# A quantised transformer layer on one core: integer blocks turned by DMA, products of ones on TensorE

## What was changed

- **Turning.** Blocks 2 to 7 are no longer turned by TensorE and copied by VectorE. SyncE issues a transposing DMA for each, from SBUF to SBUF; the integers of blocks 0 and 1 are turned as before. The transfer reads 128 partitions where the rows fill 125, so GpSimd clears the rest early, during the attention (`clear_rows`).
- **Products of ones.** TensorE multiplies ones by ones, 512 columns a product, with results that nobody reads: 9 before the attention, 22 at its end, 8 behind the product that spreads the first range, 20 ahead of and 8 behind the one that spreads the second.
- **First integers.** ScalarE rounds block 1; VectorE did. VectorE makes the first layer's scale and bias after the turned blocks 0 and 1 are copied, not before the integers.
- **Last range.** The range of the last batch is taken in two reductions, one for each tile of 125 rows.

```diff
@@ -90,6 +90,13 @@
 
+def repeat_ones(pe, bank, ones, count):
+
+    for _ in range(count):
+        pe.matmul(bank.rearrange("p (a n) -> p a n", n=P), ones,
+                  ones.rearrange("p (a n) -> p a n", a=1).broadcast_to([P, 4, P]), start=True, stop=True)
+
+
 STAGES = 5
...
@@ -438,6 +446,19 @@
 
+            def clear_rows(half_of):
+
+                if half_of == 0:
+                    pool.wait_ge(s_pre_ev, 8)
+                    pool.wait_ge(s_wq, 3)
+                else:
+                    pool.wait_ge(s_ints, 2)
+                tiles = n2_rows[96:P, half_of * half:(half_of + 1) * half, :]\
+                    .rearrange("p (i s t) d -> p i s (t d)", s=2, t=2)
+                pool.wait_ge(s_part3[0], half_of + 2)
+                pool.memset(tiles[:, 1 - half_of:4 - half_of, 1, :], 0.0).then_inc(s_clear, 1)
+                pool.wait_ge(s_clear, half_of + 1)
+
             def third_part(b, side):
@@ -453,10 +474,12 @@
                 third_part(b[1], 0)
+                clear_rows(0)
                 inverse_root(b[2], 1)
                 third_part(b[2], 1)
                 inverse_root(b[3], 0)
                 third_part(b[2], 0)
+                clear_rows(1)
                 inverse_root(b[3], 1)
...
@@ -765,9 +790,9 @@
         def _(dve):
+            dve.memset(bias_ones[:, :], 1.0).then_inc(s_pad, 1)
             dve.memset(n2_absmax[:, :], 0.0).then_inc(s_pad, 1)
             dve.memset(b2_parts[:, :], 0.0).then_inc(s_pad, 1)
-            dve.memset(bias_ones[:, :], 1.0).then_inc(s_pad, 1)
             dve.memset(bias_parts[:, :, :], 0.0).then_inc(s_pad, 1)
@@ -1002,9 +1027,12 @@
 
-                wait(dve, s_n2, 2 * b.n + 2)
-                dve.tensor_reduce(n2_absmax[0:TT, b.n:b.n + 1], n2_rows[0:TT, 2 * b.n:2 * b.n + TILES, :], AX.XY,
-                                  ALU.max, apply_absolute_value=True).then_inc(s_absmax, 1)
+                tiles = 1 if b.n == BATCHES - 1 else TILES
+                for t in range(0, TILES, tiles):
+                    wait(dve, s_n2, 2 * b.n + t + tiles)
+                    dve.tensor_reduce(n2_absmax[0:TT, b.n + t:b.n + t + 1],
+                                      n2_rows[0:TT, 2 * b.n + t:2 * b.n + t + tiles, :], AX.XY,
+                                      ALU.max, apply_absolute_value=True).then_inc(s_absmax, 1)
 
@@ -1739,7 +1767,13 @@
 
+
+            pe.wait_ge(s_pad, 1)
+            repeat_ones(pe, ps_y[:, :], bias_ones[:, :], 9)
             schedule(fill, step, range(5, 15), drain)
+
+            pe.wait_ge(s_score_max, BATCHES * GROUPS * 2 * GH)
+            repeat_ones(pe, ps_s[:, 0, :], bias_ones[:, :], 22)
 
@@ -1765,16 +1799,16 @@
         words = region // 2
-        tail = gelu[:, FC - 1, BATCHES * SEQ - region:BATCHES * SEQ]
-
-        def rows_of(m):
-            return flat[0:TT, m * region:(m + 1) * region]
-
-        def integers_at(m, bf):
-            where = tail[0:TT, :] if m == 0 else rows_of(m - 1)
+        tails = [gelu[:, FC - 1 - m, BATCHES * SEQ - region:BATCHES * SEQ] for m in range(FIRST)]
+
+        def rows_of(m, count=TT):
+            return flat[0:count, m * region:(m + 1) * region]
+
+        def integers_at(m, bf, count=TT):
+            where = tails[m][0:count, :] if m < FIRST else rows_of(m - 1, count)
             return where[:, bf * words:(bf + 1) * words].bitcast(BF16 if bf else I16)
 
-        x_t = [sb(f"x_t{i}", [P, 2, KC * BLOCK_TILES, TT + 1], BF16) for i in range(2)]
+        x_t = [sb(f"x_t{i}", [P, 2, BLOCK_TILES * KC, P], BF16) for i in range(2)]
 
...
@@ -1850,6 +1887,14 @@
         def _(sp):
+            for m in range(FIRST, BLOCKS):
+                sp.wait_ge(f_ints, m - FIRST + 1)
+                if m >= 4:
+
+                    sp.wait_ge(f_h_mm, (m // 2 - 1) * FC)
+                sp.dma_start_transpose(x_t[m // 2 % 2][:, m % 2, :, :], integers_at(m, 1, P))\
+                    .then_inc(f_xd[m % 4], 16)
+
             rows = out.rearrange("b t d -> (b t) d").rearrange("(m k p) d -> m p k d", k=2, p=TT)
...
@@ -1873,11 +1918,14 @@
             act.activation(first_gelu[:, :], ones[:, 0:1], ACT.Gelu).then_inc(f_table, 1)
+
+            act.wait_ge(f_scale, 2)
+            act.activation(integers_at(1, 0), rows_of(1), ACT.Copy, scale=n2_inv[0:TT, 0:1]).then_inc(f_first_act, 1)
             act.wait_ge(f_scale, 4)
             for s in range(SUPERS):
                 if s == SUPERS - 1:
 
-                    act.wait_ge(f_nt, 1)
+                    act.wait_ge(f_nt, FIRST)
                 for h in range(FC):
...
@@ -1913,22 +1959,17 @@
             dve.reciprocal(n2_inv[:, :], n2_scale[:, :]).then_inc(f_scale, 1)
-            dve.tensor_tensor(scale1[:, :], n2_scale[:, :], w_range[:, 0:1], ALU.mult).then_inc(f_scale, 1)
-            dve.wait_ge(f_scale, 3)
-            dve.tensor_scalar(bias1[:, :], f_b1_col[:, :], scale1[:, 0:1], None, ALU.mult).then_inc(f_scale, 1)
 
             def first_integers():
                 dve.wait_ge(f_scale, 2)
-                for m in range(FIRST):
-                    dve.tensor_scalar(integers_at(m, 0), rows_of(m), n2_inv[0:TT, 0:1], None, ALU.mult)\
-                        .then_inc(f_first, 1)
-                    dve.wait_ge(f_first, 2 * m + 1)
+                dve.tensor_scalar(integers_at(0, 0), rows_of(0), n2_inv[0:TT, 0:1], None, ALU.mult)\
+                    .then_inc(f_first_dve, 1)
+                for m, ints in ((0, f_first_dve), (1, f_first_act)):
+                    dve.wait_ge(ints, 1)
                     dve.tensor_copy(integers_at(m, 1), integers_at(m, 0)).then_inc(f_first, 1)
 
             def turned(m):
                 dve.wait_ge(f_nt, m + 1)
-                if m >= 4:
-                    dve.wait_ge(f_h_mm, (m // 2 - 1) * FC)
                 dve.tensor_copy(x_t[m // 2 % 2][:, m % 2, :, 0:TT + 1], ps_n[m % 2][:, :, 0:TT + 1]).then_inc(f_xq, 1)
@@ -1938,9 +1979,14 @@
             first_integers()
-            dve.wait_ge(f_zero, 1)
             turned(0)
             turned(1)
+            dve.tensor_tensor(scale1[:, :], n2_scale[:, :], w_range[:, 0:1], ALU.mult).then_inc(f_scale, 1)
+            dve.wait_ge(f_scale, 3)
+            dve.tensor_scalar(bias1[:, :], f_b1_col[:, :], scale1[:, 0:1], None, ALU.mult).then_inc(f_scale, 1)
+
+            dve.memset(g_absmax[:, :], 0.0).then_inc(f_zero, 1)
+            dve.wait_ge(f_zero, 1)
             for s in range(SUPERS):
@@ -1949,8 +1995,6 @@
                         ranges(s, h, 2)
-                    if s + 1 < SUPERS and h in (0, 2):
-                        turned(2 * (s + 1) + h // 2)
 
@@ -2007,12 +2051,10 @@
             def transposed(m):
-                pe.wait_ge(f_first, 2 * m + 2) if m < FIRST else pe.wait_ge(f_ints, m - FIRST + 1)
-                if m >= 2:
-                    pe.wait_ge(f_xq, m - 1)
+                pe.wait_ge(f_first, m + 1)
                 for c in range(KC):
                     for k in range(BLOCK_TILES):
-                        mm = pe.transpose(ps_n[m % 2][:, c * BLOCK_TILES + k, 0:TT],
+                        mm = pe.transpose(ps_n[m % 2][:, k * KC + c, 0:TT],
                                           integers_at(m, 1)[:, k * DIM + c * P:k * DIM + (c + 1) * P],
@@ -2023,10 +2065,14 @@
                 for b in range(2):
-                    pe.wait_ge(f_xq, 2 * s + b + 1)
+                    if s == 0:
+                        pe.wait_ge(f_xq, b + 1)
+                    else:
+
+                        pe.wait_ge(f_xd[(2 * s + b) % 4], 16 * ((2 * s + b - FIRST) // 4 + 1))
                     for c in range(KC):
                         mm = pe.matmul(ps_h[:, 2 * pair + b, 0:BLOCK], f_w1q[:, c, h * P:(h + 1) * P],
-                                       x_t[s % 2][:, b, c * BLOCK_TILES:(c + 1) * BLOCK_TILES, 0:TT],
+                                       x_t[s % 2][:, b, :, :].rearrange("p (k c) n -> p k c n", c=KC)[:, :, c, 0:TT],
                                        start=(c == 0), stop=(c == KC - 1))
@@ -2034,13 +2080,12 @@
                 .then_inc(f_all, 1)
+            repeat_ones(pe, ps_h[:, 0, :], ones_bf, 8)
             transposed(0)
             transposed(1)
             for s in range(SUPERS):
                 for h in range(FC):
                     first_layer(s, h)
-                    if s + 1 < SUPERS and h in (0, 2):
-                        transposed(2 * (s + 1) + h // 2)
 
@@ -2061,9 +2106,13 @@
                 second_bias(bank)
+
+            pe.wait_ge(f_xq, FIRST)
+            repeat_ones(pe, ps_n[0][:, :, :].rearrange("p c n -> p (c n)").bitcast(F32), ones_bf, 20)
             pe.wait_ge(g_spread, 1)
             pe.matmul(ps_h[:, 2 * PAIRS - 1, 0:P], ones[:, :], spread[1], start=True, stop=True)\
                 .then_inc(g_all_s, 1)
+            repeat_ones(pe, ps_n[0][:, :, :].rearrange("p c n -> p (c n)").bitcast(F32), ones_bf, 8)
 
```

(13 more changed lines are left out.)

## The program it belongs to

```python
h = _L0_tok_ref(x, ...)                                   # embedding, gates, layer norm: [16, 250, 256]
h = h + _L0_attn_ref(_layernorm(h), ...)                  # 16 heads, causal
h = h + _L0_ffn_ref(_layernorm(h), w1, b1, w2, b2)

def _quant_per_tensor(x):
    scale = jnp.maximum(jnp.max(jnp.abs(x)), MIN_RANGE) / 127.0
    return (round(x / scale), scale)

def _qlinear(x2d, w, b):
    xq, sx = _quant_per_tensor(x2d)
    wq, sw = _quant_per_tensor(w)
    return (jnp.matmul(xq, wq.T) + b[None, :]) * (sw * sx)

def _L0_ffn_ref(x, w1, b1, w2, b2):                       # 256 -> 1024 -> 256
    h = jax.nn.gelu(_qlinear(x.reshape(-1, 256), w1, b1), approximate=False)
    return _qlinear(h, w2, b2).reshape(x.shape)
```

## The kernel as it stood

| what | value |
|---|---|
| time, median of 3 | 516.91 us (516.54 to 517.79) |
| the profiled execution: time / span | 517.65 us / 515.7 us |
| TensorE matmul busy | 466.6 us (90%) |
| VectorE busy | 443.4 us (86%) |
| ScalarE busy | 326.5 us (63%) |
| GpSimd busy | 94.2 us (18%) |
| TensorE's granted clock, 415 to 420 / 420 to 425 / 425 to 430 us | 1.00 / 0.57 / 0.50 |
| the same, 440 to 470 / 470 to 480 / 490 to 515.7 us | 1.00 / 0.59 / 1.00 |
| transfers k_stack<-parts, 128 KB each, issue to landing | 5.1 us (median) |

### Profiler output for the unedited kernel

How to read it: one execution, slowest core, us unless ns; L and a number is a source line. 1 busy time by engine, 2 the same in 40 slices (tenths; PEclk the granted TensorE clock), 3 DMA queues, 4 the chain that set the end, 5 groups by cost and what they waited for, 6 DMA issues and landing times. The chain is left out here.

```text
span 515.7 us, 12054 instructions
## 1 busy us (share of the span) xinstructions
PE 466.6 (90%) x3870; PEld 373.9 (73%) x3870; DVE 443.4 (86%) x1800; ACT 326.5 (63%) x661; POOL 94.2 (18%) x147
## 2 busy tenths in 40 slices
PE   6887899999999999999999999999998838884997
PEld 5675678888888888888888888888776624331996
DVE  7297599999999999898999999998998945999675
ACT  0337466675766767576767667676764744985980
POOL 4013032021212122021212122022210016300000
PEclk9999799999999999999999999999998986998899
DMA  8809356281727455371917355372862000000244
GB/s 246 270 2 122 55 69 102 23 120 24 106 47 79 67 59 89 37 111 21 117 32 93 62 64 89 37 115 39 96 98 28 1 1 2 0 1 1 67 134 119
DMA packets 38899, 36.68 MB, mean 71 GB/s; under 512 B 4243, under 2 KB 38326, under 8 KB 38838
## 3 DMA queue, kind: packets, MB, share of 16 engines
q1 hardware_dynamic: 37862, 34.87, 42.3%
q10 hardware_dynamic: 976, 1.05, 0.6%
HBM read 6.65 MB, written 4.10 MB: 21 GB/s over the span
## 5 line engine op out<-in xcount | busy, mean ns | idle before, releaser
L538 ACT ACTIVATE probs<-ps_t 125x375 f32<-125x375 f32 x256 | 118.7, 486 | 90.5 <-PE ps_t L1360 87.5
L947 DVE CUSTOM_DVE_ANT_0 masked<-ps_s,causal 125x250 bf16<-125x250 f32 x256 | 91.3, 413 | 0.0
L433 POOL TENSOR_TENSOR rstd<-var_eps,minus_half 125x2 f32<-125x2 f32 x48 | 33.5, 699 | 257.3 <-DVE var_eps L1001 139.9
L1356 PE MATMUL ps_t<-q_stack,k_stack 112*125 112x250 bf16 x256 | 72.8, 284 | 2.3 <-ACT probs L538 1.8
L1360 PE MATMUL ps_t<-diagonal,ident_bf 125*125 125x250 bf16 x256 | 70.0, 273 | 0.0
L943 DVE CUSTOM_DVE_ANT_0 masked<-ps_s,causal 125x125 bf16<-125x125 f32 x256 | 58.2, 283 | 12.8 <-PE ps_s L1336 12.0
L1278 PE MATMUL bank_a<-w_sb,hid_t 128*125 128x256 f32 x256 | 61.5, 386 | 0.0
L1358 PE MATMUL ps_t<-q_stack,k_stack 112*125 112x125 bf16 x256 | 56.1, 219 | 0.0
L1372 PE MATMUL ps_y<-probs,values 125*32 125x250 f32 (+1 forms) x1024 | 54.6, 330 | 0.0
L1278 PEld LDWEIGHTS bank_a<-w_sb,hid_t 128*125 128x125 f32 x256 | 48.2, 192 | 6.7
L1335 PE MATMUL ps_s<-k_stack,q_stack 96*125 96x125 bf16 x256 | 47.7, 226 | 3.0 <-DMA k_stack<-parts 2.3
(11 more groups left out here) (168 smaller groups left out, 986.9 us busy)
## 6 DMA issues: line engine op xcount, KB each, us to landing
q_stack<-parts SPq DMA_DIRECT2D x96, 128.0 KB, 4.2
k_stack<-parts SPq DMA_DIRECT2D x96, 128.0 KB, 5.1
out<-h SPq DMA_DIRECT2D x16, 224.0 KB
n_rows<-f_w_t SPq DMA_DIRECT2D x2, 1024.0 KB, 9.6
x_sb<-x SPq DMA_DIRECT2D x2, 750.0 KB, 10.1
n_rows<-w_t ACTq DMA_DIRECT2D x1, 512.0 KB, 4.0
w_sb<-w_t SPq DMA_DIRECT2D x1, 512.0 KB
out<-h SPq DMA_DIRECT2D x16, 26.0 KB
```

The source lines that it names most:

```text
L538: act.activation(probs[g % 2][:, :, j, :], ps_t[0:TT, h % 2, 0:3 * TT], ACT.Exp, scale=HEAD_DIM ** -0.5).then_inc(s_exp, 1)
L947: dve.tensor_tensor_reduce(masked[:, j, TT:], ps_s[0:TT, 1 + j // 2, j % 2 * SEQ:(j % 2 + 1) * SEQ], causal[:, :], 1.0, LOWEST, ALU.add, A ...
L1356: pe.matmul(ps_t[0:TT, h % 2, TT:3 * TT], k[:, 0:TT], q[:, 0:SEQ], start=True, stop=False, skip_group_check=True)
```

## A guess before measuring

VectorE sets the pace before, ScalarE after: 4.4 us left of 6.3 after the 20 products' delay, 2.0 second-layer products and 0.4 spreading product make 6.8, less 0.5 for the clock: 6.3 us gained, 510.6 us, between 507.3 and 514.5.

## On the chip

Change in run time: -0.46%.

The changed kernel takes 514.7 us (median of 20), the kernel before 517.03 us beside it: a ratio of 0.9954, 95% interval 0.9937 to 0.9971, or 2.4 us (1.5 to 3.3). The profiled execution took 513.98 us, its span is 512.3 us. The ratios leave out executions in a slower state: two of the kernel before (682 and 1,039 us), one of the run without the 20 products (514.04 us, the profiled one) and two of the run in which TensorE turns all blocks.

What follows compares the result with a forecast made beforehand.

Steps and rivals of the forecast that it cites:

- what bounds the kernel: First layer of the feed-forward part: ScalarE's Gelus, 34.9 us for all 32, become the limit in place of VectorE.
- what the transfers move: End of the first layer: VectorE's last range ends near 467.6 us instead of 473.95, 6.3 us gained.
- what the 20 products of ones cost: Ahead of the second spreading product: 4.4 us after the last Gelu, delaying it about 1.9; 4.4 us of gain left.
- The first Gelu: Start of first layer: from 432.56 to about 430.4 us, by 0.67 integers, 0.3 scale and bias, 0.3 range, 0.9 clock.
- 0.5 us for a fallen clock: Before the first range: TensorE's clock may fall, so 0.5 us is taken off the summed gain of 6.8 us.
- The second layer: Behind the second range: 28 products need 3.1 us instead of 5.59, counted as 2.0, plus 0.4 for the spreading product.
- Splitting the last range: End of the attention, ahead of the first spreading product: 0.3 us, part of the first Gelu's earlier start.
- The rival that was named, slow transfers: Transposing transfers: if 10.2 us a block, six one after another, last lands at 491.6, about 545 us; slower overall 0.10.

## Afterwards

### Why the prediction was wrong

The prediction was 510.6 us, 507.3 to 514.5, a gain of 6.3 us. The kernel gained 2.4 (517.03 to 514.7, ratio 0.9954), the right way and much less.

**Right: what bounds the kernel, and what the transfers move.** VectorE's queue of ranges and copies set the pace before; with the six copies of turned blocks gone, ScalarE does. Its 32 Gelus were to take 34.9 us and took 34.53; VectorE's last range was to end 2.3 us after the last Gelu and did (468.75 after 466.43). With TensorE turning the blocks again the kernel took 516.34 us (ratio 0.9984), and without the 20 products of ones the transfers are worth 3.46 us, by traces, between the first Gelu and the product that spreads the second range, the largest value of the Gelu, over the partitions.

**The step that failed most: what the 20 products of ones cost.** The prediction saw that they start only behind the last Gelu and hold up the product that spreads the second range, but counted 0.22 us for each, 4.4 in all, and a delay of 1.9 us. They took 6.28 us, and the product waited 3.8, from 469.29 us, when its matrix was ready, to 473.08. This is the main cause of the small gain: with these products taken out the kernel takes 511.65 us, ratio 0.9883 (0.9835 to 0.9931) against 0.9954 (0.9937 to 0.9971), and the stretch from the first Gelu to the second spreading product falls from 41.18 to 37.57 us; with ten of them it is 512.03 us, ratio 0.992 (0.989 to 0.995), and 37.45 us. Of the 3.9 us between the forecast gain and the measured one, the error in this term is 1.9; the rest lies in the steps below. The mechanism was right and the size was off, because of the clock. The windows of the kernel after, over the end of the first layer (busy us and instructions by engine, then TensorE's granted clock, DMA share, GB/s):

```profile
core 0: us, PE busy (x) PEld busy (x) DVE busy (x) ACT busy (x) POOL busy (x), PEclk, DMA share, GB/s
...
464.00:466.00 2.00, 0.28 (x2) 0.00 (x0) 2.00 (x2) 2.00 (x3) 0.00 (x0) 1.00 0.00 0
466.00:468.00 2.00, 1.52 (x5) 0.64 (x6) 2.00 (x3) 0.43 (x1) 0.00 (x0) 0.81 0.00 0
468.00:470.00 2.00, 2.00 (x6) 0.73 (x5) 1.22 (x3) 0.00 (x0) 0.00 (x0) 0.50 0.00 0
470.00:472.00 2.00, 2.00 (x9) 0.80 (x8) 0.00 (x0) 0.00 (x0) 0.00 (x0) 0.84 0.00 0
472.00:474.00 2.00, 2.00 (x12) 1.05 (x11) 0.45 (x2) 0.00 (x0) 0.00 (x0) 1.00 0.00 0
```

TensorE idles for 2.2 us before the last Gelu is done (0.28 us busy from 464 to 466). The clock falls soon after it has begun with the products of ones, to 0.50 (1.2 GHz) from 468 to 470, and only then comes back. So the work that was to keep the clock ran partly at the lower level itself: 6 instructions in one stretch of 2 us, where 12 ran in the last, two of them the short spreading ones. The Trainium skill, page "TensorE: Matmul & The Clock Gate", section "What's actually happening", says that "the default state is throttled, and activity releases the throttle"; the trace agrees, with a fall to 0.50 behind an idle stretch and 1.00 again while the products of ones still run. The idle stretch alone does not decide it: in the trace with ten products of ones instead of 20 TensorE idles for the same 2.2 us, and the clock stays at 1.00.

**The first Gelu: predicted 2.1 us earlier, of which 1.8 behind the start of the first spreading product.** The profile after shows just that: 5.27 us from that product to the first Gelu instead of 7.05. But it is not the rule: the same instructions took 7.32, 5.26, 7.31 and 7.32 us in the traces of four variants that leave this stretch as the change made it (without the 20 products, with ten of them, and with TensorE turning all blocks, with the 20 and without). Where it takes 7.3, two things go wrong, and the timeline of the kernel without the 20 products, which leaves this part untouched, shows them:

```profile
427.69 2.85 PE L96 MATMUL ps_h<-ones 128*128 128x512 bf16 x8
...
432.40 1.12 POOL L1912 TENSOR_SCALAR n_rows<-n_rows,columns 125x1024 int16<-125x1024 f32 x1
432.79 0.74 DVE L1984 TENSOR_TENSOR columns<-columns,w_range 128x1 f32<-128x1 f32 x1
...
433.57 1.09 DVE L1986 TENSOR_SCALAR bias<-f_b_col,columns 128x8 f32<-128x8 f32 x1
433.59 1.04 POOL L1915 CAST n_rows<-n_rows 125x1024 bf16<-125x1024 int16 x1
...
434.69 3.34 ACT L1933 ACTIVATE gelu<-ps_h,bias,columns 128x1000 f32<-128x1000 f32 x3 [4.94 <-DVE bias L1986]
```

The clock falls among the 8 products of ones: they take 2.85 us instead of 1.97, the transposes behind them start later and run slower, and the windows of that kernel show it:

```profile
426.00:428.00 2.00, 0.63 (x4) 0.49 (x5) 0.98 (x4) 1.26 (x2) 0.00 (x0) 1.00 0.00 0
428.00:430.00 2.00, 2.00 (x8) 0.73 (x7) 1.86 (x6) 1.41 (x3) 0.07 (x1) 0.63 0.00 0
430.00:432.00 2.00, 2.00 (x18) 1.68 (x16) 0.79 (x2) 0.00 (x0) 1.93 (x2) 0.51 0.00 0
432.00:434.00 2.00, 1.82 (x10) 0.62 (x8) 1.88 (x4) 0.00 (x0) 1.84 (x3) 1.00 0.17 34
```

And the two small instructions for scale and bias, moved behind the copies, meet GpSimd, which by then is at work on block 3. They end when GpSimd's instructions end (433.53 beside 433.52, 434.66 beside 434.63) and take 0.74 and 1.09 us; ahead of the integers, with GpSimd idle, they took 0.14 and 0.23 us in the kernel before. The first Gelu waits for the bias. In the profile after the bias began in a gap between two of GpSimd's instructions and took 0.25, so the agreement there is in part luck. With scale and bias put back ahead of the integers the stretch took 6.41 us, though the clock fell there too, but the time did not move measurably (513.54 us, ratio 0.9959, 0.993 to 0.9987). The prediction set aside 0.5 us for a fallen clock and nothing for this; the two together cost 2 us where they strike. The Trainium skill, page "SBUF — State Buffer", section "Who interferes with whom", says that VectorE and GpSimd share a pair of ports that one instruction holds to its end while the other waits; the ends of these instructions agree.

**The second layer: predicted 2.4 us faster, measured 1.95.** From the second spreading product to the end of the span it takes 39.22 us instead of 41.17, of which 0.4 is the product itself (0.38 instead of 0.80 us). TensorE's products came about as fast as forecast (32 in 3.71 us, where 28 were to take 3.1), but the chain of the kernel after runs through ScalarE's integers there for 11.4 us (2.15 and 9.28): ScalarE, which worked there without a gap before too, now bounds the first part of this stage.

**What stays open.** In the profile after the first spreading product starts 1.1 us later than before (426.63 instead of 425.51). Splitting the last range gave its 0.3 us, from 1.63 to 1.33 between the end of the last normalised rows and this product, so the attention itself ends 1.4 us later in this trace. It is unchanged in its main part, and the traces of the five variants that keep it and its products of ones have that product at 427.37, 425.74, 422.16, 426.18 and 425.80 us; the difference is smaller than this spread, and no run isolates it.

Summed over the two profiled executions: 1.78 us gained before the first Gelu, 0.79 up to the second range, 1.95 behind it, and 1.12 lost before the feed-forward part, 3.4 us of span. An execution in which the first stretch takes 7.3 us gives 2 us of this back, which fits the smaller gain of the medians; how many executions do so is not known, as each kernel has one trace.

**The rival that was named, slow transfers, did not come about:** a turned block lands after 3.2 us (median), and the Gelus run without a gap.

### What to carry to other kernels

Work that only keeps an engine's clock up stands in that engine's queue like any other: it must be shorter than the wait that it fills, counted at the low clock where the clock may have fallen. Here 10 products of ones ended with the wait, at the high clock, and 20, partly at the low one, overran it by 3.8 us. The 8 behind the second spreading product fitted in 1.97 us at the high clock; without the 20 ahead of them they took 3.62 us at the low one and held up the second layer by some 1.2 us. And before a small instruction is moved out of a chain, see which other engine will be at work where it lands.

### What the runs showed that was not expected

- A transfer that turns 128 x 1,024 values of 2 bytes from SBUF to SBUF landed after 3.2 us (median of six), sooner than the plain transfers of half the bytes in the same profile (medians of 4.2 and 5.2 us), which run in the attention beside other transfers.
- The 9 products of ones at the start helped at once and then not: the first four products of the hidden layer took 1.09 us instead of 2.01, but TensorE then idled for 4.6 us until the bias was there, and the first gate's maximum came at 24.62 us. It came at 24.60 with no products of ones at all, at 23.42 in the kernel before, and between 23.05 and 25.01 in the five other traces with the 9, so no gain and no loss by them is shown there. By 65 us the traces of the kernel before and after are level again (65.40 and 65.32 us at the same instruction of GpSimd).
- With no products of ones at all the kernel took 513.26 us, ratio 0.9942 (0.9916 to 0.9968), as fast as with 67 of them (0.9954).
